# Table fills spread over two engines and split writes in the prologue of an attention phase

## The edit

POOL no longer fills `k1` and `k2`. DVE fills `q` and `k1`, each in two halves (copy 0 and copy 1), and ACT fills `k2` with ones, also by halves, by a broadcast copy from a column of ones. The four weights that the projections of q and k need are loaded first and counted by a semaphore of their own; the gate's weights are dealt with later. DVE normalises the rows of batch 0 ahead of the weights, and PE turns them before it waits for the weights. For batch 0 alone the six writes of k and the four reads into `k2` are issued by ACT's queue, beside SP's.

```diff
...
         half = sb("half", [P, 2])
+        ones = sb("ones", [P, 1], BF16)
         pick = sb("pick", [P, 2, P], BF16)
...
 
+        w_first, ones_ready = sem("w_first"), sem("ones_ready")
         w_loaded, w4_ready, consts_ready = sem("w_loaded"), sem("w4_ready"), sem("consts_ready")
...
         gate_var, gate_done, dve_passed = sem("gate_var"), sem("gate_done"), sem("dve_passed")
-        N_LOADS = 7 + P // E
+        N_LOADS, N_FIRST = 3 + P // E, 4
+        TABLES = ((q, 0), (k1, 1), (k2, 1))
         N_CONSTS = 8
...
         def _(sp):
-            def write_stack(b):
+            def write_stack(b, qks):
                 sp.wait_ge(part2_ready, b + 1)
                 sp.wait_ge(part3_ready, b + 1)
-                for qk in range(2):
+                for qk in qks:
                     for t, term in enumerate(TERMS):
...
 
-            def load_qk(b, par, hf):
+            def load_qk(b, par, hf, tables):
 
...
                     rows = slice(g * GR, g * GR + ROWS)
-                    for dst, a in ((q, 0), (k1, 1), (k2, 1)):
+                    for dst, a in tables:
                         sp.dma_start(dst[rows, par, s0:s1, :],
...
                              (wk3[:, :, :], Wk.rearrange("c (h d) -> c h d", d=3)),
-                             (wv[:, :], Wv), (wo[:, :], Wo),
                              (dirs[:, :, :].rearrange("p h d -> p (h d)"),
                               bcast_rows(head_dirs.rearrange("h d -> (h d)"), H * 3)),
-                             (scale_sb[:, :], bcast_rows(scale, 1)), (gw[:, :], gate_w)):
+                             (scale_sb[:, :], bcast_rows(scale, 1))):
+                sp.dma_start(dst, src).then_inc(w_first, 16)
+            for dst, src in ((wv[:, :], Wv), (wo[:, :], Wo), (gw[:, :], gate_w)):
                 sp.dma_start(dst, src).then_inc(w_loaded, 16)
...
                 sp.dma_start(gb[g * E:(g + 1) * E, :], gate_b.rearrange("(e a) -> e a", a=1)).then_inc(w_loaded, 16)
-            write_stack(0)
+            write_stack(0, (0,))
             sp.wait_ge(keys_filled, 3)
-            load_qk(0, 0, 0)
-            load_qk(0, 0, 1)
+            load_qk(0, 0, 0, TABLES[0:2])
+            load_qk(0, 0, 1, TABLES[0:2])
 
...
                 if kind + 2 < B:
-                    write_stack(n + 2)
-                    load_qk(n + 2, kind % 2, 0)
+                    if kind == -1:
+                        sp.wait_ge(keys_filled, 6)
+                    write_stack(n + 2, (0, 1))
+                    load_qk(n + 2, kind % 2, 0, TABLES)
                 if kind + 1 < B:
...
                 if kind + 2 < B:
-                    load_qk(n + 2, kind % 2, 1)
+                    load_qk(n + 2, kind % 2, 1, TABLES)
 
...
                                                  pattern=[[GR, 2], [-1, P]], channel_multiplier=1))
-            nc.gpsimd.memset(k1[:, :, :, :], 0.0).then_inc(keys_filled, 1)
-            nc.gpsimd.memset(k2[:, :, :, :], 1.0).then_inc(keys_filled, 1)
             third_part(0)
...
 
-            for m, name in enumerate(START):
-                run_use(name, m // 3, m)
-                if name == "proj":
-                    second_part(m + 1)
+            def fill_ones(par):
+
+                nc.scalar.activation(k2[:, par, :, :].rearrange("p s n -> p (s n)"),
+                                     ones[:, 0:1].to_broadcast([P, SETS * S]), ACT.Copy).then_inc(keys_filled, 1)
+
+            def first_keys():
+
+                act.wait_ge(part3_ready, 1)
+                for t, term in enumerate(TERMS):
+                    act.dma_start(stack[0, 1, :, t * D:(t + 1) * D, :],
+                                  parts[H * D:2 * H * D, term[1], :]).then_inc(stack_written, 16)
+                act.wait_ge(stack_written, 2 * len(TERMS) * 16)
+                act.wait_ge(keys_filled, 3)
+                for hf in range(2):
+                    s0, s1 = hf * SETS // 2, (hf + 1) * SETS // 2
+                    for g in range(2):
+                        act.dma_start(k2[g * GR:g * GR + ROWS, 0, s0:s1, :],
+                                      stack[0, 1, 2 * s0 + g:2 * s1:2].rearrange("s r n -> r s n")
+                                      ).then_inc(qk_loaded[hf], 16)
+
+            act.wait_ge(ones_ready, 1)
+            fill_ones(0)
+            run_use("xnT", 0, 0)
+            run_use("proj", 0, 1)
+            second_part(2)
+            run_use("v", 0, 2)
+            first_keys()
+            fill_ones(1)
+            run_use("xnT", 1, 3)
 
...
 
+            run_use("xnT", 0, 0)
             pe.wait_ge(w4_ready, 1)
-            for m, name in enumerate(START):
-                run_use(name, m // 3, m)
+            run_use("proj", 0, 1)
+            pe.wait_ge(w_loaded, 16 * N_LOADS)
+            run_use("v", 0, 2)
+            run_use("xnT", 1, 3)
             pe.wait_ge(pool_consts, N_CONSTS)
...
             own = Chain(dve, dve_steps, 0)
-            dve.wait_ge(consts_ready, 1)
+            nc.vector.memset(ones[:, :], 1.0).then_inc(ones_ready, 1)
             stats_of(own, 0)
-            nc.vector.memset(q[:, :, :, :], 0.0).then_inc(keys_filled, 1)
-            dve.wait_ge(w_loaded, 16 * N_LOADS)
+            nc.vector.memset(q[:, 0, :, :], 0.0).then_inc(keys_filled, 1)
+            xn_of(0)
+            dve.wait_ge(w_first, 16 * N_FIRST)
             for a, w3 in enumerate((wq3, wk3)):
...
             nc.vector.tensor_reduce(w4[:, :, :, 3], wdir[:, :, :, :], AX.X, ALU.add).then_inc(w4_ready, 1)
+            nc.vector.memset(k1[:, 0, :, :], 0.0).then_inc(keys_filled, 1)
+            run_use(own, "proj", 0, 1)
+            stats_of(own, 1)
+            xn_of(1)
+            nc.vector.memset(q[:, 1, :, :], 0.0).then_inc(keys_filled, 1)
+            nc.vector.memset(k1[:, 1, :, :], 0.0).then_inc(keys_filled, 1)
+            dve.wait_ge(w_loaded, 16 * N_LOADS)
             own.only(nc.vector.tensor_reduce(gw_mean[:, :], gw[:, :], AX.X, ALU.add))
...
             own.only(nc.vector.tensor_scalar(gw[:, :], gw[:, :], gw_mean[:, 0:1], None, ALU.subtract))
-            xn_of(0)
-            stats_of(own, 1)
-            run_use(own, "proj", 0, 1)
-            xn_of(1)
             n_start = own.n
...
```

## The computation

```python
def _layernorm(x, axis=-1, eps=1e-05):
    m = jnp.mean(x, axis=axis, keepdims=True)
    v = jnp.var(x, axis=axis, keepdims=True)
    return (x - m) / jnp.sqrt(v + eps)

def _L1_attn_ref(x, wq, wk, wv, wo, head_dirs, scale):      # h = 16 heads, q and k of 3 numbers each
    q3 = (x @ wq).reshape(b, t, h, 3).transpose(0, 2, 1, 3)
    k3 = (x @ wk).reshape(b, t, h, 3).transpose(0, 2, 1, 3)
    v = (x @ wv).reshape(b, t, h, hd).transpose(0, 2, 1, 3)
    q_on_dir = jnp.einsum('bhtd,hd->bht', q3, head_dirs)
    k_on_dir = jnp.einsum('bhtd,hd->bht', k3, head_dirs)
    scores = jnp.einsum('bhtd,bhsd->bhts', q3, k3) * scale + q_on_dir[..., :, None] * k_on_dir[..., None, :]
    scores = jnp.where(causal, scores, -jnp.inf)
    out = jnp.einsum('bhts,bhsd->bhtd', jax.nn.softmax(scores, axis=-1), v)
    return out.transpose(0, 2, 1, 3).reshape(b, t, c) @ wo

x = x + _L1_attn_ref(_layernorm(x), ...)
```

## The kernel as it stood

| | |
|---|---|
| time, median of 3 runs (lowest to highest) | 2376.83 us (2370.56 to 2379.89) |
| the profiled execution: its time, its span | 2379.57 us, 2377.9 us |
| busy PE, DVE, ACT, POOL, share of the span | 87%, 75%, 62%, 49% |
| mean granted clock of PE, share of full speed | 0.951 |
| DMA moved in the span | 65.03 MB |

### Profiler output for the unedited kernel

The page is one execution under the profiler, slowest core; times in us unless marked ns, Lnnn a source line. Parts: engine busy times, 40 slices in busy tenths (PEclk is TensorE's granted clock), DMA queues, the critical chain, the costliest instruction groups (busy, mean ns, idle before and its releaser), DMA issues. The chain is left out here.

```text
span 2377.9 us, 50374 instructions
## 1 busy us (share of the span) xinstructions
PE 2064.5 (87%) x16753; PEld 1053.0 (44%) x16753; DVE 1774.1 (75%) x3156; ACT 1482.6 (62%) x3200; POOL 1160.3 (49%) x1246
## 2 busy tenths in 40 slices
PE   6999978999999999999999999836888888888866
PEld 3666643444444444444444444423444444444343
DVE  6788755887887878878788787647888887888444
ACT  5777635666676666766667666602776776777631
POOL 5454414576545775547755477032454454554400
PEclk9999987999999999999999999956999999999977
DMA  2000000000000000000000000002212121212065
GB/s 80 2 2 2 2 16 0 1 1 0 0 0 0 0 0 0 0 0 0 0 0 0 0 0 1 1 17 59 66 49 62 46 63 47 63 52 57 4 226 173
DMA packets 69610, 65.03 MB, mean 27 GB/s; under 512 B 9153, under 2 KB 59938, under 8 KB 69410
## 3 DMA queue, kind: packets, MB, share of 16 engines
q1 hardware_dynamic: 69410, 62.49, 8.9%
HBM read 44.90 MB, written 17.56 MB: 26 GB/s over the span
## 5 line engine op out<-in xcount | busy, mean ns | idle before, releaser
L775 ACT ACTIVATE b_probT<-banks 128x512 f32<-128x512 f32 x512 | 305.9, 598 | 324.4 <-PE banks L864 324.1
L728 POOL TENSOR_TENSOR b_vprod<-b_xvg,b_wv 128x2560 f32<-128x2560 f32 x62 | 277.8, 4480 | 454.4 <-DVE b_wv L983 451.9
L1672 DVE TENSOR_REDUCE c_nmax<-banks 128x2 f32<-128x1024 f32 (+3 forms) x512 | 402.9, 817 | 105.8 <-PE banks L1549 100.6
L954 DVE TENSOR_REDUCE b_nmax<-banks 128x2 f32<-128x1024 f32 x256 | 312.4, 1221 | 192.6 <-PE banks L854 187.4
L764 ACT ACTIVATE b_prob<-banks,b_nmax 128x512 f32<-128x512 f32 x512 | 352.2, 688 | 19.6 <-DVE b_nmax L954 18.1
L1386 POOL TENSOR_SCALAR_AFFINE_SELECT c_ex<-c_ex 128x256 f32<-128x256 f32 x512 | 201.9, 406 | 318.6 <-ACT c_ex L1462 213.6
L864 PEld LDWEIGHTS banks<-ident,b_prob 128*128 128x128 f32 x2048 | 229.5, 141 | 262.7 <-issue 186.5
L1462 ACT ACTIVATE c_ex<-banks 128x512 f32<-128x512 f32 x512 | 277.6, 595 | 95.4 <-PE banks L1564 92.3
L864 PE MATMUL banks<-ident,b_prob 128*128 128x128 f32 x2048 | 313.3, 280 | 6.7 <-ACT b_probT L775 0.4
L875 PE MATMUL banks<-b_probT,b_v 128*64 128x512 f32 x1024 | 277.1, 620 | 30.4 <-issue 21.7
L854 PE MATMUL banks<-b_k,b_q 64*128 64x512 f32 x1024 | 293.7, 651 | 3.2 <-ACT b_prob L764 2.4
(11 more groups left out here) (256 smaller groups left out, 3586.8 us busy)
## 6 DMA issues: line engine op xcount, KB each, us to landing
d_w<-in_L_ffn_w SPq DMA_DIRECT2D x16, 1024.0 KB, 15.0
c_stack<-c_parts SPq DMA_DIRECT2D x192, 64.0 KB, 2.0
c_k<-c_stack SPq DMA_DIRECT2D x128, 96.0 KB
c_q<-c_stack SPq DMA_DIRECT2D x64, 96.0 KB
x<-in_L_attn_x SPq DMA_DIRECT2D x16, 256.0 KB, 2.9
out<-x SPq DMA_DIRECT2D x16, 256.0 KB, 3.7
d_b<-in_L_ffn_w SPq DMA_DIRECT2D x8, 256.0 KB
c_q<-c_shifts SPq DMA_DIRECT2D x64, 12.0 KB
```

The source lines that it names most:

```text
L728: own.only(nc.gpsimd.tensor_tensor(vprod[:, :, :, :], xvg[:, i, 0:VC].rearrange("p (a e k) -> p a e k", a=1, e=E).to_broadcast([P, H, E, DH]),
L775: nc.scalar.activation(probT[:, hh, i, :], PS[:, TURN + hh, :], ACT.Copy).then_inc(turned_taken, 1)
L954: nc.vector.tensor_reduce(nmax[:, pr % 2, i, :], PS[:, 2 * (i % 2):2 * (i % 2) + 2, :], AX.X, ALU.max, negate=True).then_inc(max_ready, 1)
L1672: last = nc.vector.tensor_reduce(nmax[:, hf, t, hh:hh + 2], PS[:, buf:buf + 2, c0:c0 + (t + 1) * P], AX.X, ALU.max, negate=True)
```

## Forecast, written ahead of the run

Only batch 0's chain of single steps, from projection to first scores, was taken to bound the kernel where the change acts. 6.2 + 1.9 + 1.0 + 3.0 + 0.4 = 12.5 us less gave 2364.3 us; predicted 2364, between 2357 and 2371.

## Measured

The kernel now needs 0.53% less time.

The changed kernel takes 2363.36 us (median of 6 runs, 2361.92 to 2364.37), against 2376.73 us before (median of 6, 2370.56 to 2379.89): 13.4 us less, a ratio of 0.9947 with a 95% interval of 0.9936 to 0.9959. The time lies 0.6 us from the predicted one.

What follows compares the result with a forecast made beforehand.

Steps and rivals of the forecast that it cites:

- chain of single steps: Batch 0's projection, three bf16 parts, twelve writes, reads back, first scores: a microsecond saved there saves one at the end.
- The third part waits 6.2 us behind the two fills: Batch 0's third bf16 part starts after POOL fills both key tables, though the second part is done; 6.2 us go.
- A DVE instruction on 128x4 numbers is held until POOL's fill ends: During POOL's first key-table fill it takes 5.93 us, delaying the subtraction behind it by about 1.9 us, which go.
- Earlier normalised rows: Batch 0's rows on DVE: halving the 3.47 us fill of q and not waiting for late loads gains some 1 us.
- The reserve: The 1 us for batch 0's normalised rows is an estimate, since POOL's remaining fill may hold DVE up again.
- Two queues for the writes: Batch 0's twelve writes, issued in 7.64 us, need half on two queues; ACT starts about 0.8 us late: 3.0 us less.
- The case of a shared issuing resource: Batch 0's writes: if the two queues shared one issuing resource, 9.5 us of the gain would be left.
- From the last write to the first scores as before, but for 0.4 us: Landing and reading back, last issue to first scores: 7.1 us, kept but for 0.4 us less.
- A later rise of PE's clock as the way to a slower kernel: Full clock 30 us later after the moved work; 26.97 us of PE work doubles, giving 2391 us; slower: chance 0.03.
- the middle terms: Two gains in batch 0's prologue: normalised rows forward by 1.0 us, writes on two queues 3.0 us less.

## Afterwards

### Why the prediction was right

The forecast was 2364 us, from 12.5 us off the prologue's chain of single steps; 2363.36 us was measured. The main cause is that the fills of the key tables left GpSimd's queue: with that part alone the kernel took 2369.4 us, against 2376.97 us of the kernel before run beside it, and with that part alone undone 2373.73 us against 2363.36. Counted from the phase's first weight load, the first scores begin at 39.44 us before, 31.42 with the fills moved, 29.58 with the new order of weights and rows added, and 27.13 with the second queue as well. The fills are thus 8.02 of 12.31 us when they are moved first, and 9.19 us when they are moved last (36.32 us with them alone undone, against 27.13).

- *The chain of single steps is the limit there, and a microsecond off it is one off the end.* It is. 12.3 us at the first scores became 13.4 us in the median. In the profiled executions the gain was 14.2 us from the first weight load to the end, 1.9 us beyond the first scores. Most of that is PE's clock near the phase's end: its last eight matmuls of 128x128 took 2.08 us at a granted clock of 0.50 (1.2 GHz) before and 1.16 us at 1.00 (2.4 GHz) after, and a group of 32 ahead of them 4.29 us (mean clock 0.54) before and 3.55 us (0.66) after, together 1.66 us. With both queues' work put back on one the eight took 2.08 us again and the 32 took 2.36 us, behind a prologue that differs by 2.45 us only; so this share goes with where the clock happens to stand and was not traced to the change. The eight, before and after:

```profile
2270.24 2.08 PE L1617 MATMUL banks<-c_wo,c_attT 128*128 128x128 f32 x8 [0.69 <-ACT c_attT L1476]
```

```profile
2255.97 1.16 PE L1646 MATMUL banks<-c_wo,c_attT 128*128 128x128 f32 x8 [0.69 <-ACT c_attT L1480]
```

- *The third part waits 6.2 us behind the two fills.* Right: the gap between the end of the second part and the start of the third fell from 6.26 to 0.15 us.
- *A DVE instruction on 128x4 numbers is held until POOL's fill ends, and makes the subtraction 1.9 us late.* Right. With the fills moved and nothing else, it took 0.17 us instead of 5.93, and the subtraction ended 1.92 us earlier.
- *Earlier normalised rows, by half a fill of q and by not waiting for late loads: 1 us.* Mis-sized, 1.84 us, and none of it came from the halved fill alone: with the fills moved and the order as before, the rows were ready 9.22 us after the first weight load, as before the change, since DVE waited 2.40 us for the last load after the shorter fill. Not waiting for it was needed. The reserve was put in because GpSimd's remaining fill of v might hold DVE up again; it did, with the four instructions on the rows in 3.66 us where the same four took 1.11 us for batch 1, and yet the step gained more. And these 1.84 us are there only once the fills of the key tables are gone: with them back on GpSimd, the third part began at 23.40 us against 23.44 before.
- *Two queues for the writes: 3.0 us.* 3.47 us: with the writes on two queues the first read came 20.46 us after the first weight load, with one 23.93. ACT's first write was issued 0.19 us after SP's, not 0.8, since PE's product for v ended in time and ACT's copy of it (0.60 us) ran while ACT issued. The case of a shared issuing resource did not come about: six issues took 3.84 us on SP beside 3.98 us on ACT, and twelve on SP alone 7.65 us.
- *From the last write to the first scores as before, but for 0.4 us.* Here the sign was wrong. From the first read to the first scores it took 5.64 us before and 6.74 us after. With the reads alone back on one queue it took 5.34 us.
- *A later rise of PE's clock as the way to a slower kernel* did not come: 49.3 us behind the first scores the clock stood at 1.00 in both.

The errors of the middle terms (+0.84 and +0.47 us) and of the last one (-1.5 us) nearly cancel, so the sum of 12.5 us came out at 12.31 us; that it did so closely is luck.

The held instruction of the kernel before (5.93 us from 1581.76 us) stands between these lines of DVE and GpSimd, two instructions that were not held (the second of them beside the first fill, 6.92 us from 1580.75 us), the late subtraction, and the second fill:

```profile
1580.34 0.86 DVE L53 BATCH_NORM_STATS2 c_stats<-x 128x6 f32<-128x128 f32 x4
...
1581.35 0.38 DVE L56 BATCH_NORM_AGGREGATE c_mv<-c_stats 128x2 f32<-128x6 f32 x4
...
1585.08 2.61 DVE L1704 TENSOR_TENSOR c_rest<-banks,c_parts 128x512 f32<-128x512 f32 x1
1587.61 6.95 POOL L1427 MEMSET c_k<- 128x8192 bf16 x1
```

The subtraction shows 2.61 us here and 0.69 us in the changed kernel. It stood behind the held instruction on DVE: with the fills back on GpSimd and the subtraction put ahead of it, the subtraction took 0.69 us in the midst of a fill. The Trainium skill, SBUF — State Buffer, section "Who interferes with whom", says that GpSimd shares a port pair with VectorE and that of `tensor_scalar` in a two-port mode and a GpSimd instruction the one that starts later blocks for the whole of the other; the trace agrees, with 5.93 us that end 0.02 us after the fill, and 0.17 us without one. The trace does not show in which mode the instruction ran.

Of the reads the changed kernel's transfers show the likely reason. ACT issued all four reads into its table within 1.81 us, both halves, while SP was still at the first half of its own. The first scores wait for the first half only, but the second half's data moved beside it. By the rates of the two stretches, an estimate: 156 GB/s over the 6.74 us from the first read to the first scores are 1.05 MB of the 1.18 MB (twelve times 96 KB) that all reads bring, where with one queue, before the change, 0.82 MB had moved by the first scores (145 GB/s over 5.64 us). In the last 4.9 us the DMA engines were 84% busy at 192 GB/s, so a second queue found little idle time to fill.

```profile
1592.00:1596.90 4.90, 0.00 (x0) 0.00 (x0) 1.14 (x4) 4.10 (x2) 0.00 (x0) 0.50 0.84 192
```

The columns are those of the busy time by stretch, with the PE clock, the DMA share and GB/s at the end. The Trainium skill, DMA: Bandwidth & Descriptors, section "Issuing engines are not separate DMA queues", says that DMAs of several engines run on the same 16 DMA engines and that issuing on more than one saves only the time to issue. The runs agree: it saved 3.47 us for the writes, whose issuing was the limit, and nothing for the reads, whose transfers were. There it cost 1.4 us (6.74 - 5.34) with table fills beside the reads, and 0.5 us (6.11 - 5.64) where the fills were back on GpSimd and none ran beside them, each from one execution; what makes it more with the fills stays open, as one queue with fills beside it was not slower (5.34 us) than without (5.64).

### What to carry to other kernels

Setup work that nobody needs yet, put ahead of a step of the chain on the same engine, costs its whole length less what it overlaps: look in the timeline for the gap between a step's last input and its start, and for what its engine did in it. Price each part of a prologue by the time at which the first work of the body begins, counted from the start of the phase, for that time repeats closely, where the kernel's own time varies by several microseconds: in the three kernels here that share the prologue as far as the third part, it began 13.56, 13.57 and 13.56 us after the first weight load. A second issuing queue helps where issuing is the limit; where the transfers are, it can let later data take time from earlier data (0.5 to 1.4 us here), so give it work of the same urgency only.

### What was not expected of the hardware

- VectorE fills 16 KB per partition with zeros twice as fast as GpSimd filled the same amount: 3.47 us for `c_q` before, which the trace lists as 4096 words of 32 bits, against 6.92 us for `c_k`, listed as 8192 numbers of 16 bits. GpSimd's fill of 4096 f32 numbers took 3.51 us. The time goes with the number of elements, not of bytes, in these rows. The Trainium skill, VectorE: DVE Perf Modes, section "Zero memsets can be issued as uint32 (trn2)", says that a memset takes one cycle per element whatever its type, and that a VectorE memset of zeros can therefore be issued at 4 bytes per element; the trace agrees, with `c_q`, a table of bf16, filled as 32-bit words. GpSimd's fill of zeros was left at 16 bits.
- ACT fills a half table, 4096 bf16 numbers, in 3.61 to 3.62 us in all four executions that have such fills, with fills by DVE beside it for 0.2 to 1.8 us in most and for 3.2 us in one.
